# Second halves of a mix block in a fused attention and channel-mix layer: the order of y's transposition, the mixes and z's gating

## The chip, the cores and the metric

The kernel runs on the 8 cores of one Trainium2 chip, each with its own two sequences of the batch; the cores don't talk to each other. The metric is the device time of one execution on the slowest core, in microseconds (us). The engines of a core are PE (TensorE, matmuls), DVE (VectorE), ACT (ScalarE), POOL (GpSimd) and SP (SyncE, which here only issues DMAs). Each works through its own queue in order; semaphores join them.

## The reference

Two layers, each with a residual and a layer norm. The first is linear attention with 16 heads of 32, the second a channel mix:

```
x = layernorm(x + attention(x))         # q, k: rmsnorm, rope, relu; vk = v_ext^T k; res = vk q
                                        # attn = res[:-1] / (res[-1] + 1e-6); out = rmsnorm(attn @ Wout.T + bout)
x_prev = x shifted by one token         # zero at the start of a sequence
xr = mu_r * x + (1 - mu_r) * x_prev
xk = mu_k * x + (1 - mu_k) * x_prev
r = sigmoid(xr @ W_r.T)
k_act = relu(xk @ W_k.T) ** 2
x = layernorm(x + r * (k_act @ W_v.T))
```

All is float32, 16 x 1024 tokens of 512 channels; a core has 2048 tokens, that is 16 tiles of 128 tokens.

## The kernel before

**Precision.** Each large matmul is made of three: every operand is split into a high part (a rounding copy by ACT) and a low part (operand minus high part, by DVE or POOL), and PE sums high x high, high x low and low x high (`product`, L398 to 409, its matmuls at L404, L406 and L407).

**Stages.** The program runs over slots s = 0 to 32. In slots 0 to 15 tile s gets its q, k and v; from slot 9 on the attention output of tile n = s - 9 is made, and with m = s - 10 the tail of the tile before (output norm, residual, layer norm, giving y). From slot 16 on the channel mix runs in 8 blocks of two tiles, two slots to a block: block b has a first half (slot 16 + 2b) and a second half (slot 17 + 2b). Attention tiles go on beside it until slot 24, so blocks 0 to 3 and the first half of block 4 have both, and from the second half of block 4 on the mix is alone.

**What a block does.** In its first half PE makes the key product of the block (`key_product`, L495, into psum_q, 48 matmuls of 256 columns) and the receptance product of its first tile (`receptance_product`, L507, psum_k). ACT turns the key product into relu and squares (`key_act`, L774: L778, L781, L783), DVE makes its low part (`key_low`, L1095, at L1098). In the second half PE makes the value products (`value_product`, L519, psum_kv and psum_v). ACT makes the gate (`gate_of`, L788), DVE multiplies (`gated`, L1101, at L1105), POOL adds y (`z_residual`, L1357), DVE takes mean and variance (`z_stats`, L1107, at L1054 and L1056), POOL makes the inverse deviation and shift (`inverse_std`, L1322, and `mean_shift`, L1330), and ACT writes the normalised z (`z_write`, L800, at L792), which SP stores.

**The mixes.** y is needed with channels on the partitions and one token back. DVE's `y_transpose` (L1062, at L1066) transposes 32 x 32 squares of a tile into the one buffer y_blocks, after the tile before it has left that buffer (it waits for y_out). SP sends it to memory with 4 DMAs (`y_leave`, L310, at L314) and reads it back, squares put in place, with 4 for each tile (`y_return`, L316, at L328); both tiles of a block are brought back in the second half of a block ahead. In each slot SP's queue has this order: the load of a residual tile, `y_leave`, `y_return`, the store of a finished tile. ACT then makes the share of the token before, (1 - mu) * x_prev, in 8 pieces of 128 x 256 (`before_part`, L748, at L760: four for the key mix, four for the receptance mix). DVE adds mu * x to each (`mixed`, L1070, at L1086). ACT makes high parts of two pieces at a time (`mixed_high`, L763, at L772). The low parts of the key mix are DVE's (`mixed_low`, L1089, at L1093), those of the receptance mix POOL's (`mixed_low`, L1361, at L1365). The key product waits for both low parts, piece by piece.

**When the mixes are made.** The order on each engine is written out by hand in the slot loops: PE's at L589, ACT's at L874, DVE's at L1185, POOL's at L1394. `key_mix_ahead(b)` is true for blocks 5, 6 and 7: their four key mixes are made at the end of the first half of the block before. For blocks 1 to 4 they are made in the second half of the block before. The receptance mixes and all high and low parts of the key mix are always made in the second half. POOL's low parts of the receptance mix stand in the first half of the block that uses them.

## Time and profile before

| | us |
|---|---|
| three timed runs | 383.92, 384.18, 364.2 |
| their median | 383.92 |
| the profiled execution | 364.01 |
| its span, from the first to the last instruction, slowest core | 362.2 |
| spans of the eight cores | 358.8 to 362.2 |
| PE busy (share of the span) | 344.6 (95%) |
| DVE busy | 272.4 (75%) |
| ACT busy | 226.3 (62%) |
| POOL busy | 191.7 (53%) |

The shares are means over stages that differ, and a pipelined matmul counts as busy from its start to its end. Durations and waits are therefore read stage by stage from the rows that stand further down. The granted TensorE clock is 0.997 of full speed on average, and it is 1.00 in all stretches until the last matmul.

### The profile page before, as it was taken

The page shows a single profiled execution, that of the slowest core. Times are in us where ns is not written, and L with a number is a line of the kernel's source. Part 1 is how long each engine was busy: PE and PEld are TensorE (multiplying, and loading weights), DVE is VectorE, ACT ScalarE, POOL GpSimd, SP SyncE. Part 2 cuts the span into 40 slices and gives each one's busy share as a digit, 9 for nine tenths or more (in the row PEclk, how much of TensorE's full clock was granted, in tenths as well). Part 3 has the DMA queues.
Part 4 walks back from the last instruction along what each step waited for, and adds up shares of the span by engine and source line. Part 5 has one row for each costly group of instructions (what it writes and reads, how often), then busy time and mean ns, then how long its engine had stood idle before and what let it go on. Part 6 is the DMA issues. An engine that isn't in the chain of part 4 may idle for free.

```text
span 362.2 us, 6460 instructions; the slowest of 8 cores (358.8 to 362.2 us)
## 1 busy us (share of the span) xinstructions
PE 344.6 (95%) x2167; PEld 282.2 (78%) x2167; DVE 272.4 (75%) x455; ACT 226.3 (62%) x462; POOL 191.7 (53%) x295
## 2 busy tenths in 40 slices
PE   8999999999999999999999999999999997978993
PEld 5787888878677888888687898888887976766983
DVE  3768656555879878986699999999999658475634
ACT  5867566558566565654886585684874965736741
POOL 2037744444336657657663386495593864417352
PEclk9999999999999999999999999999999999999998
DMA  7996101111101231137305142423414414133011
GB/s 178 318 316 177 31 32 30 31 29 60 58 3 58 61 87 31 48 78 213 102 6 110 43 103 88 80 70 96 99 56 118 99 59 80 52 95 65 32 58 58
DMA packets 54947, 30.84 MB, mean 85 GB/s; under 512 B 35585, under 2 KB 44417, under 8 KB 54914
## 3 DMA queue, kind: packets, MB, share of 16 engines
q1 hardware_dynamic: 54914, 30.43, 31.3%
q8 instruction: 17, 0.28, 0.3%
q14 instruction: 16, 0.13, 0.1%
HBM read 22.03 MB, written 8.39 MB: 84 GB/s over the span
## 4 chain that ended last, share of the span: by engine, by line
PE 50%; DVE 20%; POOL 10%; issue 8%; ACT 6%; DMA 4%; SPq 1%; DVEq 0%; POOLq 0%; ACTq 0%
DVE area L1086 6%; PE psum_k L404 5%; PE psum_k L406 5%; PE psum_k L407 5%; PE psum_q L404 4%; PE psum_q L407 4%; PE psum_q L406 4%; PE psum_v L404 4%; PE psum_v L406 4%; PE psum_v L407 4%; POOL wa_lo L1365 3%; DVE q_prod L1018 2%; PE psum_o L404 2%; DMA y_mid<-y_blocks 2%; PE psum_o L407 2%
## 5 line engine op out<-in xcount | busy, mean ns | idle before, releaser
L1267 POOL TENSOR_TENSOR area<-area 128x256 f32<-128x256 f32 x32 | 24.1, 774 | 49.3 <-DVE area L988 49.3
L404 PE MATMUL psum_q<-wa_hi,key_hi 128*128 128x256 f32 x128 | 36.7, 287 | 6.1 <-DVE wa_lo L1093 6.1
L772 ACT ACTIVATE wa_hi<-area 128x512 fp32r<-128x512 f32 x32 | 19.6, 625 | 36.0 <-DVE area L1086 36.0
L404 PE MATMUL psum_v<-wa_hi,area_r 128*128 128x512 f32 (+1 forms) x92 | 36.9, 401 | 0.0
L406 PE MATMUL psum_q<-wa_lo,key_hi 128*128 128x256 f32 x128 | 36.2, 283 | 0.0
L407 PE MATMUL psum_q<-wa_hi,key_lo 128*128 128x256 f32 x128 | 36.2, 283 | 0.0
L406 PE MATMUL psum_v<-wa_lo,area_r 128*128 128x512 f32 (+1 forms) x92 | 35.5, 386 | 0.0
L407 PE MATMUL psum_v<-wa_hi,area_r 128*128 128x512 f32 (+1 forms) x92 | 35.4, 385 | 0.0
L1086 DVE SCALAR_TENSOR_TENSOR area<-area,mu 128x256 f32<-128x256 f32 x64 | 34.0, 586 | 0.0
L1324 POOL TENSOR_SCALAR var_eps<-mean_var 128x1 f32<-128x1 f32 x32 | 11.0, 342 | 42.9 <-DVE mean_var L1056 40.1
L1359 POOL TENSOR_TENSOR area<-area,y 128x512 f32<-128x512 f32 x15 | 20.9, 1396 | 23.1 <-DVE area L1105 23.1
L1267 POOL TENSOR_TENSOR q_ring<-area 128x256 f32<-128x256 f32 x32 | 23.9, 766 | 14.1 <-DVE area L988 14.1
L404 PEld LDWEIGHTS psum_q<-wa_hi,key_hi 128*128 128x128 f32 x128 | 24.5, 191 | 7.6 <-issue 7.5
L1319 POOL TENSOR_TENSOR h_sum<-h_sum,x_res 128x512 f32<-128x512 f32 x16 | 22.4, 1403 | 10.7 <-DVE h_sum L1049 10.7
L1098 DVE TENSOR_TENSOR area_r<-area,area_r 128x512 fp32r<-128x512 f32 x16 | 18.8, 1176 | 11.9 <-ACT area L783 11.9
L404 PE MATMUL psum_k<-wa_hi 128*128 128x512 f32 x64 | 25.3, 396 | 2.4 <-POOL wa_lo L1365 2.4
L760 ACT ACTIVATE area<-area,mu_rest 128x256 f32<-128x256 f32 x56 | 24.5, 499 | 3.8 <-DMA area<-y_mid 3.8
L404 PE MATMUL psum_k<-wa_hi,area_r 128*128 128x512 f32 x64 | 25.4, 398 | 1.1 <-DVE wa_lo L958 1.1
L404 PE MATMUL psum_o<-fold_hi,qT_hi 128*128 128x512 f32 x64 | 25.8, 403 | 0.2
L404 PE MATMUL psum_q<-wa_hi,area_r 128*128 128x512 f32 x64 | 25.4, 398 | 0.0
L406 PE MATMUL psum_o<-fold_lo,qT_hi 128*128 128x512 f32 x64 | 25.0, 390 | 0.0
L406 PE MATMUL psum_k<-wa_lo,wa_hi 128*128 128x512 f32 x64 | 25.0, 390 | 0.0
(184 smaller groups left out, 1057.1 us busy)
## 6 DMA issues: line engine op xcount, KB each, us to landing
area<-x_T SPq DMA_DIRECT2D x16, 256.0 KB, 2.9
x_res<-x SPq DMA_DIRECT2D x16, 256.0 KB, 2.9
y_mid<-y_blocks SPq DMA_DIRECT2D x64, 64.0 KB
area<-y_mid SPq DMA_DIRECT2D x64, 64.0 KB, 2.7
out<-area SPq DMA_DIRECT2D x15, 256.0 KB, 2.1
y<-w_kqv SPq DMA_DIRECT2D x8, 256.0 KB, 6.6
y<-w_ffn SPq DMA_DIRECT2D x6, 256.0 KB, 9.3
q_ring<-w_kqv SPq DMA_DIRECT2D x4, 256.0 KB, 8.2
```

The source lines that it names most:

```text
L404: nc.tensor.matmul(psum, lhs_hi(c), rhs_hi(c), start=(c == 0 and not onto), stop=False, skip_group_check=onto)
L406: nc.tensor.matmul(psum, lhs_hi(c), rhs_lo(c), start=False, stop=False, skip_group_check=onto)
L407: last = nc.tensor.matmul(psum, lhs_lo(c), rhs_hi(c), start=False, stop=(c == KC - 1), skip_group_check=onto)
L760: nc.scalar.activation((mix_k, mix_r)[i // KC][:, c], yT[:, b % 2, c, 0:BLK], ACT.Copy, scale=mu_rest[:, 1 - i // KC, c:c + 1]).then_inc(a ...
L772: nc.scalar.activation(hi[:, c:c + 2], mix[:, c:c + 2], ACT.Copy).then_inc(a_m, 1)
L1086: nc.vector.scalar_tensor_tensor(out=mix, in0=y_part, scalar=mu[:, 1 - i // KC, c:c + 1], in1=rest, op0=ALU.mult, op1=ALU.add).then_inc(d_ ...
L1098: nc.vector.tensor_tensor(uT_lo[:, 2 * i:2 * i + 2], act_u[:, i], f32(uT_hi[:, 2 * i:2 * i + 2]), ALU.subtract).then_inc(d_ul, 1)
L1267: last = nc.gpsimd.tensor_tensor(parts[0][:, :, side], parts[1][:, :, side], parts[2][:, :, 1 - side], ALU.add)
L1319: nc.gpsimd.tensor_tensor(h_sum[:, n % 2, :], h_sum[:, n % 2, :], x_res[:, n % 2, :], ALU.add) \
L1324: nc.gpsimd.tensor_scalar(var_eps[:, place, n:n + 1], mean_var[:, place, n, 1:2], LN_EPS, None, ALU.add).then_inc(eps_added, 1)
L1359: nc.gpsimd.tensor_tensor(z[:, t % 2, :], z[:, t % 2, :], y[:, t % Y_RING, :], ALU.add).then_inc(p_z, 1)
L1365: nc.gpsimd.tensor_tensor(xr_lo[:, c], mix_r[:, c], f32(xr_hi[:, c]), ALU.subtract).then_inc(p_ml, 1)
```

## The change

It moves instructions on three engines and adds and removes none; PE's and SP's own orders stay as they are.

- ACT, first half of blocks 1 to 4: the first key activation now stands ahead of the z write, as it already did in blocks 5 to 7.
- DVE, second halves: for blocks 0 to 3 the four key mixes of the next block stand directly behind the attention denominator, ahead of the statistics of h and the scaling of q; their low parts stand ahead of the gating of z; and the transposition of y is the last instruction of the second half, behind the deviation of z. For blocks 4 and 5 the transposition also goes to the end, behind low parts, gating, receptance mixes and deviation.
- POOL: for blocks 5 to 7 the low parts of the receptance mix are made in the second half of the block before, behind the residual of z and ahead of its inverse deviation.

```diff
@@ -902,14 +902,10 @@
                     if not key_mix_ahead(b):
                         mixed_high(b, 2)
                         mixed_high(b, 3)
-                    if n is None:
-                        key_act(b, 0)
-                        z_write(BT * b - 2)
-                        key_act(b, 1)
-                    else:
-                        z_write(BT * b - 2)
-                        key_act(b, 0)
-                        key_act(b, 1)
+                    key_act(b, 0)
+                    z_write(BT * b - 2)
+                    key_act(b, 1)
+                    if n is not None:
                         o_squares(n)
                     if key_mix_ahead(b + 1):
                         for i in range(KC):
@@ -1234,29 +1230,23 @@
                         q_low(n)
                         if n + 1 < TILES:
                             q_denominator(n + 1)
+                    if b + 1 < BLOCKS and not key_mix_ahead(b + 1):
+                        for i in range(KC):
+                            mixed(b + 1, i)
                     if m is not None:
                         h_stats(m)
                     if n is not None and n + 1 < TILES:
                         q_scale(n + 1)
-                    if s - Y_LAG < TILES:
-                        y_transpose(s - Y_LAG)
-                    if b + 1 < BLOCKS and not key_mix_ahead(b + 1):
-                        mixed(b + 1, 0)
-                        mixed(b + 1, 1)
-                    if n is not None:
-                        gated(BT * b)
-                    if b + 1 < BLOCKS and not key_mix_ahead(b + 1):
-                        mixed(b + 1, 2)
-                        mixed(b + 1, 3)
                     if b + 1 < BLOCKS:
                         mixed_low(b + 1, 0)
                         mixed_low(b + 1, 1)
-                    if n is None:
-                        gated(BT * b)
+                    gated(BT * b)
                     if b + 1 < BLOCKS:
                         for i in range(KC, 2 * KC):
                             mixed(b + 1, i)
                     z_stats(BT * b)
+                    if s - Y_LAG < TILES:
+                        y_transpose(s - Y_LAG)
 
         @block.gpsimd
         def _(pool):
@@ -1409,8 +1399,9 @@
                 elif b == BLOCKS:
                     inverse_std(1, LAST, d_zm, p_zv, p_zi)
                 elif not second:
-                    mixed_low(b, 0)
-                    mixed_low(b, 1)
+                    if not key_mix_ahead(b):
+                        mixed_low(b, 0)
+                        mixed_low(b, 1)
                     if m is not None:
                         residual(m)
                     if b + 1 < BLOCKS:
@@ -1433,6 +1424,9 @@
                         inverse_std(0, m, d_mv, p_ve, p_is)
                         mean_shift(0, m, p_is, p_sh)
                     z_residual(BT * b)
+                    if key_mix_ahead(b + 1):
+                        mixed_low(b + 1, 0)
+                        mixed_low(b + 1, 1)
                     if tail_tile(s + 1) is not None:
                         o_rms(tail_tile(s + 1))
                     inverse_std(1, BT * b, d_zm, p_zv, p_zi)
```

DVE, second half of block 3, from the end of the attention denominator to the end of the half, in the kernel before (y_blocks is the buffer that leaves to memory, the area with mu a mix, wa_lo a low part of the key mix, psum_kv the value product that is gated):

```order
L1030 RECIPROCAL den<-den 128x16
L1054 BN_STATS stats<-h_sum 128x6
L1056 BN_AGGR mean_var<-stats 128x2
L1037 SCALAR_TENSOR_TENSOR q_scaled<-q_ring,den 128x512
L1066 STREAM_TRANSPOSE y_blocks<-y 128x4x4x32
L1086 SCALAR_TENSOR_TENSOR area<-area,mu 128x256 x2
L1105 TENSOR_TENSOR area<-psum_kv,area 128x512
L1086 SCALAR_TENSOR_TENSOR area<-area,mu 128x256 x2
L1093 TENSOR_TENSOR wa_lo<-area,wa_hi 128x2x256 x2
L1086 SCALAR_TENSOR_TENSOR area<-area,mu 128x256 x4
L1054 BN_STATS stats<-area 128x6
L1056 BN_AGGR mean_var<-stats 128x2
```

The same stretch of the same engine in the changed kernel, whose lines are numbered 4 lower from here on:

```order
L1026 RECIPROCAL den<-den 128x16
L1082 SCALAR_TENSOR_TENSOR area<-area,mu 128x256 x4
L1050 BN_STATS stats<-h_sum 128x6
L1052 BN_AGGR mean_var<-stats 128x2
L1033 SCALAR_TENSOR_TENSOR q_scaled<-q_ring,den 128x512
L1089 TENSOR_TENSOR wa_lo<-area,wa_hi 128x2x256 x2
L1101 TENSOR_TENSOR area<-psum_kv,area 128x512
L1082 SCALAR_TENSOR_TENSOR area<-area,mu 128x256 x4
L1050 BN_STATS stats<-area 128x6
L1052 BN_AGGR mean_var<-stats 128x2
L1062 STREAM_TRANSPOSE y_blocks<-y 128x4x4x32
```

The four key mixes went to the front, the gating behind the low parts, and the transposition from before the mixes to the last place.

DVE, second half of block 4, where attention is over except for the tail of the last tile (h_sum is its sum), in the kernel before:

```order
L1049 SCALAR_TENSOR_TENSOR h_sum<-psum_o,rms,gain_o 128x512
L1054 BN_STATS stats<-h_sum 128x6
L1056 BN_AGGR mean_var<-stats 128x2
L1066 STREAM_TRANSPOSE y_blocks<-y 128x4x4x32
L1093 TENSOR_TENSOR wa_lo<-area,wa_hi 128x2x256 x2
L1105 TENSOR_TENSOR area<-psum_kv,area 128x512
L1086 SCALAR_TENSOR_TENSOR area<-area,mu 128x256 x4
L1054 BN_STATS stats<-area 128x6
L1056 BN_AGGR mean_var<-stats 128x2
```

The same stretch of DVE in the changed kernel:

```order
L1045 SCALAR_TENSOR_TENSOR h_sum<-psum_o,rms,gain_o 128x512
L1050 BN_STATS stats<-h_sum 128x6
L1052 BN_AGGR mean_var<-stats 128x2
L1089 TENSOR_TENSOR wa_lo<-area,wa_hi 128x2x256 x2
L1101 TENSOR_TENSOR area<-psum_kv,area 128x512
L1082 SCALAR_TENSOR_TENSOR area<-area,mu 128x256 x4
L1050 BN_STATS stats<-area 128x6
L1052 BN_AGGR mean_var<-stats 128x2
L1062 STREAM_TRANSPOSE y_blocks<-y 128x4x4x32
```

The transposition went behind two low parts, the gating, four mixes and the deviation.

POOL, second half of block 4 and the start of block 5's first half, in the kernel before (the area with y is the residual of z, wa_lo a low part of the receptance mix, the copy is the last token of the block before):

```order
L1359 TENSOR_TENSOR area<-area,y 128x512
L1324 TENSOR_SCALAR var_eps<-mean_var 128x1
L1327 TENSOR_TENSOR inv_std<-var_eps,half 128x1
L1332 TENSOR_SCALAR shift<-mean_var,inv_std 128x1
L1365 TENSOR_TENSOR wa_lo<-area,wa_hi 128x2x256 x2
L1345 COPY area<-area 128x4
```

The same stretch of POOL in the changed kernel:

```order
L1349 TENSOR_TENSOR area<-area,y 128x512
L1355 TENSOR_TENSOR wa_lo<-area,wa_hi 128x2x256 x2
L1314 TENSOR_SCALAR var_eps<-mean_var 128x1
L1317 TENSOR_TENSOR inv_std<-var_eps,half 128x1
L1322 TENSOR_SCALAR shift<-mean_var,inv_std 128x1
L1335 COPY area<-area 128x4
```

The two low parts went ahead of the three instructions that make the inverse deviation and the shift of z.

## Rows read from the trace of the kernel before

**Rows 1.** Stretch and length; busy PE, weight load, DVE, ACT, POOL; clock, DMA, GB/s.

```profile
230.00:254.00 24.00, 23.15 (x130) 20.09 (x128) 23.04 (x39) 15.95 (x32) 15.71 (x23) 1.00 0.35 88
...
300.00:320.00 20.00, 17.41 (x96) 14.67 (x96) 10.99 (x20) 11.97 (x23) 8.24 (x11) 1.00 0.34 79
```

**Rows 2.** PE's waits in total, longest last, and matmuls of its timeline, wait in brackets.

```profile
PE psum_q L404 <- DVE wa_lo L1093: 6.1, 5, 2.1
PE psum_k L404 <- POOL wa_lo L1365: 2.4, 2, 1.2
...
255.10 0.36 PE L404 MATMUL psum_q<-wa_hi,key_hi 128*128 128x256 f32 x1 [0.90 <-DVE wa_lo L1093]
...
300.20 0.36 PE L404 MATMUL psum_q<-wa_hi,key_hi 128*128 128x256 f32 x1 [1.46 <-DVE wa_lo L1093]
...
320.96 0.36 PE L404 MATMUL psum_q<-wa_hi,key_hi 128*128 128x256 f32 x1 [2.14 <-DVE wa_lo L1093]
...
339.47 0.28 PE L404 MATMUL psum_q<-wa_hi,key_hi 128*128 128x256 f32 x1
...
347.99 0.39 PE L404 MATMUL psum_kv<-wa_hi,area_r 128*128 128x512 f32 x1
```

**Rows 3.** DVE's timeline, second half of block 2, and the last row of block 3's.

```profile
244.88 0.75 DVE L1049 SCALAR_TENSOR_TENSOR h_sum<-psum_o,rms,gain_o 128x512 f32<-128x512 f32 x1 [0.49 <-POOL rms L1313]
...
250.46 0.70 DVE L1066 STREAM_TRANSPOSE y_blocks<-y 128x512 f32<-128x512 f32 x1
251.08 0.84 DVE L1086 SCALAR_TENSOR_TENSOR area<-area,mu 128x256 f32<-128x256 f32 x2
...
252.45 1.90 DVE L1086 SCALAR_TENSOR_TENSOR area<-area,mu 128x256 f32<-128x256 f32 x2
...
281.98 0.18 DVE L1056 BATCH_NORM_AGGREGATE mean_var<-stats 128x2 f32<-128x6 f32 x1
```

**Rows 4.** The round trip of tile 15 over the timelines of DVE, SP and ACT.

```profile
319.53 0.71 DVE L1066 STREAM_TRANSPOSE y_blocks<-y 128x512 f32<-128x512 f32 x1 [5.64 <-DMA y_mid<-y_blocks]
...
322.64 5.16 SPq L328 DMA_DIRECT2D area<-y_mid  x8
...
330.40 1.71 ACT L760 ACTIVATE area<-area,mu_rest 128x256 f32<-128x256 f32 x4 [1.06 <-DMA area<-y_mid]
```

**Rows 5.** ACT's shares for block 5, then DVE's timeline, second half of block 4.

```profile
289.03 1.70 ACT L760 ACTIVATE area<-area,mu_rest 128x256 f32<-128x256 f32 x4
...
295.32 0.69 DVE L1054 BATCH_NORM_STATS2 stats<-h_sum 128x6 f32<-128x512 f32 x1 [1.41 <-POOL h_sum L1319]
...
298.77 0.71 DVE L1066 STREAM_TRANSPOSE y_blocks<-y 128x512 f32<-128x512 f32 x1 [2.53 <-DMA y_mid<-y_blocks]
299.40 1.25 DVE L1093 TENSOR_TENSOR wa_lo<-area,wa_hi 128x512 fp32r<-128x512 f32 x2
...
301.18 2.70 DVE L1086 SCALAR_TENSOR_TENSOR area<-area,mu 128x256 f32<-128x256 f32 x4
303.79 0.68 DVE L1054 BATCH_NORM_STATS2 stats<-area 128x6 f32<-128x512 f32 x1
```

**Rows 6.** ACT's timeline behind block 6's shares: z write, second high part.

```profile
313.43 0.82 ACT L792 ACTIVATE area<-area,shift,inv_std 128x512 f32<-128x512 f32 x1 [2.55 <-POOL shift L1332]
...
315.95 0.62 ACT L772 ACTIVATE wa_hi<-area 128x512 fp32r<-128x512 f32 x1
```

**Rows 7.** Block 7: timelines of POOL, ACT and DVE between gating and value product.

```profile
342.22 0.22 POOL L1324 TENSOR_SCALAR var_eps<-mean_var 128x1 f32<-128x1 f32 x1 [1.99 <-DVE mean_var L1056]
...
343.43 3.00 POOL L1365 TENSOR_TENSOR wa_lo<-area,wa_hi 128x512 fp32r<-128x512 f32 x2
...
344.23 0.80 ACT L792 ACTIVATE area<-area,shift,inv_std 128x512 f32<-128x512 f32 x1
...
345.42 0.60 ACT L778 ACTIVATE area<-psum_q 128x512 f32<-128x512 f32 x1 [0.39 <-PE psum_q L407]
...
347.31 0.93 DVE L1098 TENSOR_TENSOR area_r<-area,area_r 128x512 fp32r<-128x512 f32 x1 [2.04 <-ACT area L783]
```

## The prediction

> **What bounds the kernel now.** I read the busy time by stretches first. From 230 to 254 us, one block's length, DVE is busy 23.04 of 24 us and PE 23.15; from 300 to 320 DVE is busy 10.99 of 20 us and PE 17.41 [rows 1]. So there are two stages: one in which attention tiles and mix blocks run together and DVE is full, and one from block 4's second half on in which no compute engine is full. Next came PE's timeline, for its waits [rows 2]. For VectorE's low part of the key mix it waits five times, 6.1 us: 1.46 us at 300.20, 2.14 us at 320.96, and three times some 0.8 to 0.9 us in the first stage, one of them at 255.10. For GpSimd's low part of the receptance mix it waits twice, 2.4 us, both in the second stage. That is 8.5 us in all: the most that the change could win if nothing took the place of these waits.
>
> Then DVE's rows. In the second half of block 2 the transposition of y stands at 250.46 in front of the mixes, with no wait; DVE's only idle time of the 24 us is 0.49 us at the half's first instruction [rows 3]. In block 4 the transposition waits 2.53 us until 298.77 for the transfer of the tile before it, and the low parts stand behind it, although their high parts were ready [rows 5]; in block 5 it waits 5.64 us until 319.53 [rows 4]. These two waits are what PE's 1.46 and 2.14 us come from.
>
> Last I read what hangs on the transposition. Its tile leaves to memory in 4 DMAs and comes back, with the tile before it, in 8, and only then can ScalarE begin the four shares of the token before (L760) of that block. Block 7 shows the whole way without cover: transposition done at 319.53 + 0.71 = 320.24, leaving issued by 322.64, coming back issued from then on for 5.16 us, ScalarE starts at 330.40 having waited for just this transfer [rows 4]. Round trip: 10.16 us.
>
> **First stage: no gain.** Blocks 0 to 3. Moving the key mixes forward makes their low parts ready some 2 us earlier and removes the 0.8 to 0.9 us wait of PE. But the DVE work of a block is the same instructions, and DVE's row is full: the first half takes as long as it takes to get from one output scaling (L1049) over ScalarE and GpSimd to the next, the second half is DVE work end to end. Two mixes beside a GpSimd addition take 1.90 us, two free ones 0.84 [rows 3]; four that begin with the addition take 2.70, as it ends before they do [rows 5]. The old order has two of the eight beside the addition, the new one four that begin with it, and four free. Sum about +0.1 us per block. The denominator's scaling is 1.7 us later (four free mixes): it ended where the transposition began, at 250.46, and now ends at about 252.2. PE wants it ahead of its key product, at about 253.6 by the old order (255.10 less the 0.90 us wait and the transposes of 0.6) and 0.9 earlier if PE runs ahead: covered. The gating is 2 us later, and its bank is wanted only by the next block: covered. Bounds: 0.5 us per block gained if the 0.49 us wait goes too, 1.0 us per block lost if the first four mixes also fall beside GpSimd (0.95 instead of 0.42 each is 2.1 us for four; an addition of 1.3 to 1.5 us covers half of them). I take 0, as GpSimd has nothing large there: it waits for the statistics. PE is 0.9 us ahead, which DVE does not follow.
>
> **What the move costs there.** The transposition of tile 11 (block 3) goes from before the mixes to after the deviation of z. In block 3 that row ends at 281.98 + 0.18 = 282.16 [rows 3]; the transposition takes the place at the end of the same work, so it is done at about 282.2, where it was done at about 275.1 (in block 2 the two places are 7 us apart: 250.46 and, 24 us before block 3's, 258.2). The leave, the return and the store behind them on SyncE's queue all move with it. 282.2 + 10.16 = 292.3: ScalarE's shares for block 5, which started at 289.03 [rows 5], start 3.3 us late. From here on the round trip is the bound, and I follow it.
>
> **Second stage, step by step.**
> - Block 5's shares at 292.3. The four mixes end 2.2 us later (1.7 us of shares and one mix), then transposition 0.62, output scaling 0.70, wait for the residual 1.41, statistics 0.8 [rows 5]: 298.0. Low parts of the key mix now follow directly: PE's key product of block 5 starts at 298.8, 1.4 us before its 300.20. The wait of 1.46 us is gone.
> - Low parts, gating, four mixes and deviation took 299.40 to 303.79 + 0.86 = 304.65, so 5.2 us [rows 5]; then the transposition, 0.7: done at 303.9 instead of 299.5. Its wait for the tile before is gone, and it is still 4.4 us late, because the work now ahead of it is longer than that wait.
> - Block 6's shares: 303.9 + 10.16 = 314.1. The old shares of block 6 ended ahead of the z write of 313.43 [rows 6].
> - From shares to products: shares 1.64, then z write, gate, first high part, two shares, up to the second high part 2.52, which takes 0.62 [rows 6]: 4.8 us; the second low part 0.69 more, and PE needs it only six matmuls (0.7 us) in. So products start at shares + 4.8 = 318.9, against 320.96: 2.1 us ahead. By its own work PE would be there at about 316 (298.8 plus the 20.76 between the two old starts, less the waits of 1.2 and 2.14 and a little drain): it waits 3 us and more instead of 2.14.
> - Tile 15: second low part ends at 314.1 + 5.5 = 319.6, then 4.8 us of gating, mixes, deviation and transposition: 324.4 against 320.24. Block 7's shares at 334.6, products at 334.6 + 4.8 = 339.4, against 339.47 in the old order, where PE did not wait. All of PE's lead is gone: term -0.1 us.
> - GpSimd's receptance low parts move ahead of the inverse deviation. The two waits of 1.2 us vanish, but what they gave is inside the round trip above. In block 7 they cost: counted from the start of its key products, gating ends at 1.3, two of the next mixes at 3.2, the high part at 3.9, both low parts (3.00 us) at 6.9, the inverse deviation and shift (342.22 to 343.43) at 8.1. Only then can the z write run, and behind it on ScalarE stands the second key activation: 347.31 - 344.23 = 3.08, less 0.39 of its wait for PE, so 2.7; low part 0.93: 11.7. PE's first value product wants it at 347.99 - 339.47 = 8.52, and 1.36 us of matmuls later: 9.9 [rows 2, 7]. Term +1.8 us. In blocks 5 and 6 a second receptance product lies between (2.7 us), and nothing is lost. Bounds: 0, if something of DVE's or PE's comes later still; 2.5, if the low parts are slowed further.
> - ScalarE in the first stage: the key activation ahead of the z write is 0.7 us earlier. In blocks 1 to 3 DVE is busy with its queue when it comes, and in block 4 the round trip comes last whatever it does. 0.
>
> Sum: -0.1 + 1.8 = +1.7 us on 362.2 us of span, and 364.0 + 1.7 = 365.7 us for the execution. The profiled execution (364.01 us) stands with the fastest of the three timed runs (364.2); the other two, and with them the median of 383.92, lie 5.4% above it. The profile shows only the lower level, so the forecast is made there.
>
> **A rule against the row.** The round trip is 10.16 us by the rows [rows 4]. The Trainium skill, page "DMA: Bandwidth & Descriptors", section "Anatomy of one DMA", has about 2.0 us fixed for a transfer issued from GpSimd plus bytes over 436 GB/s; for 64 KB that is an estimate of 2.15 us, 4.3 us there and back. By that the shares of blocks 6 and 7 would not come last. The trace does not agree: the twelve issues, one behind the other, last from 320.24 to 322.64 + 5.16 = 327.80, before the last landing. The sum above stands without this.
>
> **Rivals.**
> 1. The return stays hidden (2 in 10). If only about 6 us of the round trip count (leaving and coming back overlap better when the queue is otherwise empty), block 5's shares start at 289 as before and PE runs through: products of block 5 at about 298, then 2 x 17.35 us of PE work to block 7's at 332.7, which is 6.8 us earlier than 339.47, less the 1.8 us at the value product: 359.0. For it: PE's waits in rows 2 do name the low parts. Against: the 10.16 us are measured, and 5.16 us of them are issue alone.
> 2. Slower: the first stage stretches (14 in 100). Each return is 7 us later there too: block 4's shares can start only at 258.2 + 10.16 = 268.4. If that, and mixes that fall beside GpSimd, cost DVE 1 us in each of four blocks, everything behind is 4 us later: 369.7. It decides once ScalarE's shares begin after DVE asks for them, which in block 4 is near 273 (the old place of the mixes, 250.46 + 0.62 + 24.0 = 275.1, less the 2 us of work that now stands behind them). Against it: 268.4 leaves 4 us.
> 3. GpSimd's new place costs nothing and the round trip decides alone: 363.9. It lies inside the forecast's range.
>
> **Numbers.** Forecast 60 in 100, own range 362 to 368.5; rival 1 20, own range 356 to 361; rival 2 14, own range 367 to 373; 6 left for others. About 2% (7.3 us) is what a measurement of this kernel can tell from no change. Faster by more needs nearly all 8.5 us of waits: 0.05 from rival 1 and 0.01 from the rest. Slower by more needs 371.3: 0.04 from rival 2, 0.02 from the forecast's tail, 0.02 from the rest. The range runs from 359 to 387: its low end takes in most of rival 1, its upper end is there since two of the three runs shown lie at 384, and the same level for the changed kernel would be about 386. At the profile's own level the range would be 359 to 370.
>
> **What would show it.** Right: DVE's transposition of tile 11 ends near 282 and ScalarE's shares of blocks 5, 6 and 7 wait for the DMA and start near 292, 314 and 334; PE waits near 3 us for the key low parts of blocks 6 and 7 and 1 to 2 us at block 7's first value product; no wait for GpSimd's low parts. Wrong: shares that start without a wait for the DMA, PE's first products of block 7 before 336, or blocks 1 to 3 with a period other than 24.0 to 24.2 us.

## The result, and the profile after

Ten runs of each kernel on one chip: ratio of the changed kernel to the one before 1.0052, 95% interval [1.0033, 1.0072]. It is 0.5% slower, no difference by the bound of 2%. Each kernel's times lie at two levels some 5% apart (about 364 and 384 us before, 365 to 367 and 385 to 387 after), so the medians of all ten, 364.21 and 376.01 us, differ by how many runs fell on which level, and the ratio is taken at the lower one. The profiled execution took 367.15 us, its slowest core (core 5) a span of 365.4, where it was 364.01 and 362.2.

Lines of the changed kernel are 4 lower on PE, ACT and DVE where the change has passed: DVE's transposition L1062, mix L1082, low part L1089, gating L1101, L1094 for the low part of the key activation. POOL's low part is L1355.

The waits by groups for the kernel after, in total, times and longest (the first answers to the first of [rows 2]; the last row was 3.8, 2, 2.7 in the kernel before):

```profile
PE psum_q L404 <- DVE wa_lo L1089: 6.7, 4, 4.5
PE psum_kv L404 <- DVE area_r L1094: 1.4, 1, 1.4
...
ACT area L760 <- DMA area<-y_mid: 23.5, 7, 6.0
```

The row for POOL's low parts is gone, as the change meant. DVE's low parts cost more than before (6.7 against 6.1 us), and in fewer, longer waits. Where they stand, from PE's timeline of the kernel after:

```profile
298.60 0.36 PE L404 MATMUL psum_q<-wa_hi,key_hi 128*128 128x256 f32 x1 [1.68 <-DVE wa_lo L1089]
...
319.99 0.55 PE L404 MATMUL psum_q<-wa_hi,key_hi 128*128 128x256 f32 x1 [4.50 <-DVE wa_lo L1089]
...
339.69 0.36 PE L404 MATMUL psum_q<-wa_hi,key_hi 128*128 128x256 f32 x1 [0.26 <-DVE wa_lo L1089]
340.91 0.38 PE L404 MATMUL psum_q<-wa_hi,key_hi 128*128 128x256 f32 x1 [0.28 <-DVE wa_lo L1089]
...
351.68 0.50 PE L404 MATMUL psum_kv<-wa_hi,area_r 128*128 128x512 f32 x1 [1.37 <-DVE area_r L1094]
```

These are the starts of the key products of blocks 5, 6 and 7, a second short wait inside block 7's, and the first matmul of block 7's value product that has to wait. What the low parts wait for themselves stands on ACT, at the shares of the token before (the third row above, and ACT's timeline of the kernel after):

```profile
268.33 1.72 ACT L760 ACTIVATE area<-area,mu_rest 128x256 f32<-128x256 f32 x4 [2.00 <-DMA area<-y_mid]
...
292.07 1.71 ACT L760 ACTIVATE area<-area,mu_rest 128x256 f32<-128x256 f32 x4 [5.05 <-DMA area<-y_mid]
...
315.71 1.71 ACT L760 ACTIVATE area<-area,mu_rest 128x256 f32<-128x256 f32 x4 [5.98 <-DMA area<-y_mid]
...
335.40 1.71 ACT L760 ACTIVATE area<-area,mu_rest 128x256 f32<-128x256 f32 x4 [4.68 <-DMA area<-y_mid]
```

And where the round trips begin (kernel after, timelines of DVE and SP):

```profile
279.37 0.69 DVE L1062 STREAM_TRANSPOSE y_blocks<-y 128x512 f32<-128x512 f32 x1
...
304.06 0.69 DVE L1062 STREAM_TRANSPOSE y_blocks<-y 128x512 f32<-128x512 f32 x1
...
325.11 0.69 DVE L1062 STREAM_TRANSPOSE y_blocks<-y 128x512 f32<-128x512 f32 x1
...
280.09 2.25 SPq L314 DMA_DIRECT2D y_mid<-y_blocks  x4
282.45 6.51 SPq L328 DMA_DIRECT2D area<-y_mid  x8
```

No transposition waits for its buffer any more, but the shares wait for the transfer in all seven blocks, 23.5 us in all. From the transposition's end to the shares it is 12.0 us for tile 11 (280.06 to 292.07), 11.0 for tile 13 and 9.6 for tile 15; it was 10.16 where it could be measured before [rows 4].

Last the clock, from the windows of core 5 of the kernel after (columns as in [rows 1]):

```profile
300.00:320.00 20.00, 15.50 (x88) 13.29 (x86) 10.46 (x18) 10.36 (x20) 8.35 (x12) 0.97 0.25 54
320.00:325.00 5.00, 5.00 (x23) 5.00 (x24) 4.50 (x7) 2.95 (x6) 2.13 (x2) 0.50 0.33 107
325.00:330.00 5.00, 5.00 (x35) 4.70 (x34) 2.06 (x4) 3.52 (x7) 4.31 (x7) 0.92 0.23 58
```

Behind the 4.50 us wait the granted clock is 0.50, the lower of its two levels (1.2 of 2.4 GHz), until some way past 325. The key product of block 6 lasts 8.37 us (319.99 to 328.36), where 5.8 is usual at the full clock.

**Where the time went.** By PE's timelines, the key product of block 4 starts at 279.11 in the kernel before and 277.30 after, and the value product of block 4 at 293.13 and 291.32: the first stage is 1.8 us shorter. From there to the last matmul's start it is 63.05 us before (356.18) and 67.34 after (358.66), 4.3 us longer, and behind it another 0.7. That makes the 3.2 us between the two profiled spans. The ratio of all runs is worth 1.9 us; if the first stage gains its 1.8 us in a typical run too, the second takes some 3.7 us more there (an estimate) rather than 5.0.

### The profile page after: what moved, and what is told of

The parts are those of the page before. It is cut to its first block, busy times and chain, and to the rows that moved or that the text cites. A ratio compares the mean times of both kernels' runs of the same rounds, so it can differ in the third digit from the quotient of the medians.

```text
span 365.4 us, 6460 instructions; the slowest of 8 cores (361.6 to 365.4 us)
## 1 busy us (share of the span) xinstructions
PE 346.5 (95%) x2167; PEld 284.4 (78%) x2167; DVE 268.9 (74%) x455; ACT 226.6 (62%) x462; POOL 192.5 (53%) x295
## 4 chain that ended last, share of the span: by engine, by line
PE 42%; DVE 23%; POOL 9%; issue 8%; SPq 6%; ACT 5%; DMA 5%; DVEq 0%; POOLq 0%; ACTq 0%
DVE area L1082 8%; PE psum_k L404 4%; SPq L328 4%; PE psum_v L404 4%; PE psum_k L407 4%; PE psum_k L406 4%; PE psum_q L404 4%; PE psum_q L407 4%; PE psum_q L406 4%; PE psum_v L406 3%; PE psum_v L407 3%; DMA area<-y_mid 2%; DVE stats L1050 2%; POOL wa_lo L1355 2%; PE psum_o L404 2%
## 5 line engine op out<-in xcount | busy, mean ns | idle before, releaser
L1257 POOL TENSOR_TENSOR area<-area 128x256 f32<-128x256 f32 x32 | 24.1, 775 | 49.7 <-DVE area L984 49.7
L404 PE MATMUL psum_q<-wa_hi,key_hi 128*128 128x256 f32 x128 | 38.1, 298 | 6.7 <-DVE wa_lo L1089 6.7
L1082 DVE SCALAR_TENSOR_TENSOR area<-area,mu 128x256 f32<-128x256 f32 x64 | 34.6, 601 | 12.2 <-ACT area L760 12.2
L760 ACT ACTIVATE area<-area,mu_rest 128x256 f32<-128x256 f32 x56 | 24.5, 498 | 23.5 <-DMA area<-y_mid 23.5
L406 PE MATMUL psum_q<-wa_lo,key_hi 128*128 128x256 f32 x128 | 37.4, 292 | 0.0
L407 PE MATMUL psum_q<-wa_hi,key_lo 128*128 128x256 f32 x128 | 37.3, 291 | 0.0
L404 PEld LDWEIGHTS psum_q<-wa_hi,key_hi 128*128 128x128 f32 x128 | 25.7, 201 | 8.1 <-issue 7.6
L1094 DVE TENSOR_TENSOR area_r<-area,area_r 128x512 fp32r<-128x512 f32 x16 | 16.0, 1001 | 14.6 <-ACT area L783 14.6
L1355 POOL TENSOR_TENSOR wa_lo<-area,wa_hi 128x512 fp32r<-128x512 f32 x16 | 21.8, 1381 | 7.8 <-ACT wa_hi L772 7.8
L406 PEld LDWEIGHTS psum_q<-wa_lo,key_hi 128*128 128x128 f32 x128 | 25.7, 201 | 0.0
L407 PEld LDWEIGHTS psum_q<-wa_hi,key_lo 128*128 128x128 f32 x128 | 25.7, 201 | 0.0
```

The lines of the kernel that those rows point to most:

```text
L404: nc.tensor.matmul(psum, lhs_hi(c), rhs_hi(c), start=(c == 0 and not onto), stop=False, skip_group_check=onto)
L406: nc.tensor.matmul(psum, lhs_hi(c), rhs_lo(c), start=False, stop=False, skip_group_check=onto)
L407: last = nc.tensor.matmul(psum, lhs_lo(c), rhs_hi(c), start=False, stop=(c == KC - 1), skip_group_check=onto)
L760: nc.scalar.activation((mix_k, mix_r)[i // KC][:, c], yT[:, b % 2, c, 0:BLK], ACT.Copy, scale=mu_rest[:, 1 - i // KC, c:c + 1]).then_inc(a ...
L1082: nc.vector.scalar_tensor_tensor(out=mix, in0=y_part, scalar=mu[:, 1 - i // KC, c:c + 1], in1=rest, op0=ALU.mult, op1=ALU.add).then_inc(d_ ...
L1094: nc.vector.tensor_tensor(uT_lo[:, 2 * i:2 * i + 2], act_u[:, i], f32(uT_hi[:, 2 * i:2 * i + 2]), ALU.subtract).then_inc(d_ul, 1)
```

## The experiments

Each ratio is to the kernel before, timed beside the kernel in question. The first four kernels ran on one chip, where the kernel before took 366.4 us (median) and had a mean granted clock of 0.985; the other eight ran on another, where it took 364.2 and 364.1 us at a clock of 0.997. Ratios of the same chip can be set against each other closely, ratios of different chips only with care.

### Undoing and doing the parts

**The change with the transposition back at its old place**, ahead of the low parts, all else as changed:

```diff
                         q_scale(n + 1)
+                    if s - Y_LAG < TILES:
+                        y_transpose(s - Y_LAG)
                     if b + 1 < BLOCKS:
...
                     z_stats(BT * b)
-                    if s - Y_LAG < TILES:
-                        y_transpose(s - Y_LAG)
```

> The change, with one part undone: y's transposition stands ahead of the low parts of the key mix again, mixes and GpSimd part stay. Theory (the round trip of y, begun 5 to 7 us later, is what sets the second stage): ScalarE's shares of block 5 begin near 287 without waiting for the DMA, the 4.5 us wait of PE ahead of block 6's key product falls to 2 to 3 us, block 7's products begin near 335 instead of 339.7, and the time is 2 to 4 us below before, ratio 0.990 to 0.996. Rival (GpSimd's new place, or the mixes' new place, costs the time): ratio stays at 1.003 to 1.007.

Measured: 0.9997 [0.9986, 1.0007]. The loss is gone, but the gain I expected isn't there. So the place of the transposition costs the change its 0.5%, and the rest of the change is worth nothing in this form. Its trace shows what came last in its stead, the wait for the buffer of [rows 4] and [rows 5], now 2.27 and 5.10 us, and PE waiting 2.31 and 2.09 us behind it.

**The change without GpSimd's part** (low parts of the receptance mix back in the first half, behind which the condition `key_mix_ahead` falls away):

```diff
                 elif not second:
-                    if not key_mix_ahead(b):
-                        mixed_low(b, 0)
-                        mixed_low(b, 1)
+                    mixed_low(b, 0)
+                    mixed_low(b, 1)
...
                     z_residual(BT * b)
-                    if key_mix_ahead(b + 1):
-                        mixed_low(b + 1, 0)
-                        mixed_low(b + 1, 1)
```

> The change, with GpSimd's part undone: the receptance low parts stand in the first half again. Theory (round trip sets the second stage): PE's wait of 1.4 us at block 7's first value product goes, waits of 1 to 2.5 us ahead of the receptance products come back, the wait ahead of block 6's key product shrinks by as much, block 7's products begin where they do in the change; ratio 1.002 to 1.006. Rival (GpSimd's place costs the time): ratio 1.000 or below.

Measured: 1.0015 [1.0002, 1.0027], between my range and the rival's, against 1.0052 with it (not on this chip). PE's waits for POOL's low parts are back, three of them (1.23, 1.39 and 1.40 us), the wait at block 7's value product is gone, and so is the low clock: it is 1.00 in both stretches from 300 to 340 us. PE's idle time is cut in smaller pieces, the longest 1.69 us.

What the part costs isn't the wait at the value product, though. From block 7's key product to the last matmul this kernel takes 19.26 us and the change 18.97: the waits for POOL have taken the place of that wait. The difference stands earlier, and one piece of it is the part itself. In the second half of block 4 POOL's moved low part runs beside DVE's four receptance mixes. With the part (kernel after, DVE and POOL):

```profile
299.57 3.74 DVE L1082 SCALAR_TENSOR_TENSOR area<-area,mu 128x256 f32<-128x256 f32 x4
...
300.06 1.54 POOL L1349 TENSOR_TENSOR area<-area,y 128x512 f32<-128x512 f32 x1
301.56 1.48 POOL L1355 TENSOR_TENSOR wa_lo<-area,wa_hi 128x512 fp32r<-128x512 f32 x1
```

and without it:

```profile
300.75 2.71 DVE L1082 SCALAR_TENSOR_TENSOR area<-area,mu 128x256 f32<-128x256 f32 x4
...
301.24 1.54 POOL L1349 TENSOR_TENSOR area<-area,y 128x512 f32<-128x512 f32 x1
```

The transposition of tile 13 stands behind these mixes and comes 1.03 us later for it (11.99 us behind the start of block 5's shares instead of 10.96), and the round trip starts that much later. All four kernels that have both the late transposition and POOL's part show the mixes at 3.74 or 3.75 us; the two with the late transposition and without the part show 2.70 and 2.71. In all, the kernel without the part reaches block 7's key product 3.1 us earlier than the change, counted from block 0's: 1.03 us by the mixes, 1.06 in the first stage, where the part changes nothing, and 1.06 in the trip of tile 13, which the runs don't explain. So not all of the difference between 1.0052 and 1.0015 is shown to be the part's.

**The kernel before with the transposition last, and nothing else:**

```diff
                         q_scale(n + 1)
-                    if s - Y_LAG < TILES:
-                        y_transpose(s - Y_LAG)
...
                     z_stats(BT * b)
+                    if s - Y_LAG < TILES:
+                        y_transpose(s - Y_LAG)
```

> The kernel before, with one edit of the change: y's transposition is the last instruction of the second half. Theory (round trip): shares of blocks 5, 6, 7 wait for the DMA, block 7's products begin at 339 to 341, ratio 1.000 to 1.005. Rival (the order of mixes and low parts costs the time, and the late transposition only frees the low parts): ratio 0.990 to 0.997, as the transposition no longer holds them up by 2.5 and 5.6 us.

Measured: 1.0045 [1.0029, 1.0061]. By itself the late place costs nearly as much as the whole change. With the new order of mixes, low parts and z write beside it, it is the 1.0015 above: that order gives 0.3% back, and POOL's part takes it again. The shares wait 3.50, 7.08 and 6.25 us for the transfer in blocks 5, 6 and 7.

**Can the trip be shortened?** The change, with the return of a block's even tile issued half a block earlier, so that only 4 of the 8 return DMAs follow the last leave:

```diff
+                if not second and 1 <= b < BLOCKS - 2:
+                    y_return(BT * (b + 2))
                 if s == MIX_START or (second and 0 <= b < BLOCKS - 2):
                     for t in range(BT):
-                        y_return(BT * (b + 1 + second) + t)
+                        if b == 0 or t == 1:
+                            y_return(BT * (b + 1 + second) + t)
```

> The change, with the round trip made shorter and nothing moved on a compute engine: for blocks 3 to 7 the even tile's four return DMAs are issued in the half before, right behind its leaving, so that only four returns follow the odd tile's. Theory (the round trip of 10 to 12 us is the bound): it gets 2 to 3 us shorter, three times in a row, block 7's products begin 3 to 5 us earlier than 339.7, ratio 0.990 to 0.998. Rival (the round trip only fills time that something else sets): ratio 1.003 to 1.007.

Measured: 1.0067 [1.0046, 1.0088]: no gain, and my expectation missed clearly. SP's timeline of this kernel, and ACT's shares of block 5:

```profile
282.21 2.33 SPq L314 DMA_DIRECT2D y_mid<-y_blocks  x4
287.18 3.26 SPq L328 DMA_DIRECT2D area<-y_mid  x3
...
294.11 1.31 ACT L763 ACTIVATE area<-area,mu_rest 128x256 f32<-128x256 f32 x3 [4.96 <-DMA area<-y_mid]
```

The return of the odd tile can't be issued before the leave has landed: 287.18 - 284.54 = 2.64 us after its last issue. The even tile's 4 returns had filled just this gap, so taking them out freed nothing. The trip is a chain of issue, landing, issue and landing, 11.9 us here (and 9.4 and 10.6 for tiles 13 and 15, 0.7 us less in all three together than in the change). It also shows that the prediction's picture of twelve issues end to end was right in sum but not in kind: the queue is not full because it has much to issue, it would stand idle otherwise. The Trainium skill's rule (page "DMA: Bandwidth & Descriptors", section "Anatomy of one DMA"), which is for transfers issued from GpSimd, had given me an estimate of 2.15 us for one transfer. The 2.64 us from the last leave's issue to the return are of that size (2.71 and 2.87 for tiles 13 and 15); what the 4.3 us there and back left out are the issues on SyncE, 2.3 us for four leaves and 2.5 to 4.0 us for four returns.

### The clock

**The change with 12 matmuls that nobody reads ahead of block 6's key product** keeps PE busy in part of the 4.50 us. My text speaks of blocks 6 and 7; the kernel has these matmuls for block 6 alone, so what it says of a pad at block 7 doesn't apply:

```diff
+                    for _ in range({6: 12}.get(b, 0)):
+                        nc.tensor.matmul(psum_t[:, :], ones_r[:, 0:P], ones_r[:, :], start=True, stop=True)
                     for i in range(PAIRS):
                         key_product(b, i)
```

> The change, with 12 matmuls that nobody reads (512 columns, into psum_t, some 2.7 us) on PE ahead of the key products of blocks 6 and 7, where it stood idle. Theory A (after PE's wait of 3 to 4.5 us ahead of block 6 the granted clock is 0.5 for some us, but block 7's products begin when the round trip allows): clock 1.00 from 320 to 330, block 6's key product 5.8 instead of 8.4 us, block 7's products at most 0.3 us earlier by it, but block 7's pad pushes them back by the 2 us that it is longer than the wait there; ratio 1.005 to 1.012. Theory B (the lower clock is what the change costs): block 7's products 2 us earlier than with the change, ratio 1.000 or below.

Measured: 1.0074 [1.0054, 1.0094]. The products start at 319.98, where it was 319.99: what they wait for isn't PE's, and the remaining wait is 2.14 us; but the granted clock is still 0.66 from 320 to 325, and 0.66 again from 340 to 345. So this run didn't take the low clock away, and can't tell what it costs.

**The kernel with the early transposition, and 6 such matmuls ahead of the key products of blocks 5 and 6:**

> e1_y_early (transposition early, rest of the change kept) with 6 unread matmuls (1.4 us) ahead of the key products of blocks 5 and 6, inside PE's waits of 2.3 and 2.1 us. In e1 the clock was 0.65 and 0.57 just behind these waits and both key products took 7.3 instead of 5.8 us, and PE had no wait afterwards. Theory (the lower clock took back what the early transposition won): both key products 5.8 us, time 2 to 3 us below e1, ratio 0.991 to 0.995. Rival (the clock costs nothing, since DVE or ScalarE come last): ratio 0.999 to 1.001, as e1.

Measured: 1.0022 [1.0003, 1.0041]; I had expected a gain, and even the rival's range was lower. Here the clock is 1.00 from 300 to 340. Beside the trace of the kernel with the early transposition alone (which ran on the other chip): the key product of block 7 starts at 338.02 instead of 340.64, of which 0.97 us is from the start of the program (186.69 and 187.66 for block 0's), so it is 1.65 us earlier. And then PE's timeline of this kernel has:

```profile
321.29 0.36 PE L404 MATMUL psum_q<-wa_hi,key_hi 128*128 128x256 f32 x1 [2.07 <-DVE wa_lo L1091]
...
349.73 0.50 PE L404 MATMUL psum_kv<-wa_hi,area_r 128*128 128x512 f32 x1 [1.35 <-DVE area_r L1096]
```

The wait at the value product takes back 1.35 of the 1.65 us, and from block 0's key product to the last matmul it is 170.0 us, where it was 170.3. So in this pair the low clock stood in a place where PE would otherwise have waited; the chain over POOL, ACT and DVE in block 7 runs 11.7 us from the key product's start (349.73 - 338.02), just as forecast, and comes last as soon as PE is early enough.

### The buffer

In the old order the transposition waits for the tile before to leave y_blocks. If that is what really comes last, a second buffer must be worth something. In these kernels odd tiles from tile 13 on are transposed into q_prod, which attention no longer needs by then, and leave from there:

```diff
+        q_blocks = q_prod[:, :].rearrange("p (j x) -> p j x", j=GROUPS)
+
+        def blocks_of(t):
+            return q_blocks if t > TB + 4 and t % 2 else y_blocks[:, :, :]
...
-                need(dve, y_out, 16 * GROUPS * t)
+                last_use = t - 1 if t <= TB + 4 else t - 2
+                if t != TB + 5:
+                    need(dve, y_out[last_use % 2], 16 * GROUPS * (last_use // 2 + 1))
```

**Second buffer, the change with the early transposition:**

> e1_y_early with a second buffer for the transposed tile from tile 12 on (odd tiles use q_prod, which is free by then), so that the transposition neither waits for the tile before (2.3 and 5.1 us in e1) nor starts late. Theory (the one buffer holds up the low parts of the key mix in e1 and in the kernel before; the late place holds up the round trip in the change): low parts follow their high parts, PE's waits ahead of key products under 1 us, clock 1.00 throughout, ratio 0.982 to 0.990. Rival (PE would wait there for something else, the mixes or ScalarE): ratio 0.996 or above.

Measured: 0.9846 [0.9826, 0.9867], as expected. **Second buffer, the kernel before:**

> The kernel before with the second buffer of e8 and nothing of the change. Theory: its two waits of the transposition (2.5 and 5.6 us) go, with them PE's 1.46 and 2.14 us ahead of the key products of blocks 5 and 6; its waits for GpSimd's low parts (1.2 us each) stay or grow: ratio 0.988 to 0.993, 1 to 2 us above e8. Rival (the transposition's wait was not what held the key products up): ratio 0.998 to 1.001.

Measured: 0.9837 [0.9819, 0.9855], better than the 0.988 to 0.993 that I expected and level with the kernel above: beside the second buffer the rest of the change is worth nothing. PE's waits ahead of the key products of blocks 5 and 6 are gone, and of the 2.4 us for POOL's low parts, which I expected to stay, 0.64 are left. Both kernels are 1.6% faster, clear of no change but inside the bound of 2%. The first of them in the timelines of DVE and PE:

```profile
295.74 0.68 DVE L1069 STREAM_TRANSPOSE q_prod<-y 128x512 f32<-128x512 f32 x1
...
311.03 0.67 DVE L1069 STREAM_TRANSPOSE q_prod<-y 128x512 f32<-128x512 f32 x1
...
342.65 0.50 PE L409 MATMUL psum_kv<-wa_hi,area_r 128*128 128x512 f32 x1 [1.35 <-DVE area_r L1101]
```

Tiles 13 and 15 are transposed at 295.74 and 311.03 without a wait, where it was 298.77 and 319.53 [rows 4, 5]. What is left in the second stage is the chain of POOL's moved low parts.

**Second buffer, the change as it is, with its late transposition:**

> The change as it stands, with the second buffer for the transposed odd tiles from tile 13 on; the transposition keeps its late place, behind the deviation of z. Theory: in the changed order VectorE never waits for the buffer (its transpositions run without a wait), what comes last is the round trip that starts too late. So the second buffer should do nothing here: ratio to before 1.002 to 1.008, as the change's own 1.0052, ScalarE's shares of blocks 5, 6 and 7 still wait 4 to 6 us for the transfer. Rival: the buffer alone is worth its 1.6% in any order; then 0.984 to 0.992 and the shares wait less than 2 us.

Measured: 1.0053 [1.0033, 1.0074]: the buffer is worth nothing here, as expected. Shares of block 6 in this kernel, ACT's timeline:

```profile
314.57 0.91 ACT L765 ACTIVATE area<-area,mu_rest 128x256 f32<-128x256 f32 x2 [6.02 <-DMA area<-y_mid]
```

So the two are one bound seen from two sides. The transfer of y comes last; in the old order its start is held by the buffer, in the new one by the place in DVE's queue.

### Putting it together

**One buffer, early transposition, without GpSimd's part:**

> One buffer, transposition at its old place, key mixes early, GpSimd part left out. The kernel with the same order and the GpSimd part measured 0.9997. Theory: there VectorE's waits for the buffer come last in blocks 5 and 6 whatever GpSimd does, and the GpSimd part costs at the value product of block 7 only when PE gets there early; it had 0.33 us there. So 0.997 to 1.001. Rival: GpSimd's part is worth its 2.4 us of waits in this order; then without it 1.003 to 1.007.

Measured: 0.9987 [0.9963, 1.0011], beside 0.9997 [0.9986, 1.0007] with the GpSimd part on the other chip: as long as the buffer binds, that part is worth nothing either way. **The same with the second buffer:**

> Second buffer, transposition at its old place ahead of the mixes, key mixes early, z write between the key activations, but GpSimd's receptance low parts where they stood before (behind the inverse deviation). Theory: the 1.35 us for which PE waited at block 7's first value product with the second buffer and the change's GpSimd part goes, and at most half of it comes back as waits for GpSimd's low parts in blocks 5 to 7: ratio 0.979 to 0.984, below the 0.9846 of the same kernel with the GpSimd part. Rival: the waits for GpSimd's low parts (1.2 to 1.4 us each in the run without the GpSimd part) come back in full, 3 us and more: 0.987 to 0.993.

Measured: 0.9812 [0.9783, 0.9841], an interval that overlaps the one with GpSimd's part. The wait of 1.35 us at the value product is gone; one of 1.23 us for POOL's low part came in block 5. **And the same, but the transposition late in blocks 0 to 2:**

```diff
-                    if s - Y_LAG < TILES:
+                    if b > 2 and s - Y_LAG < TILES:
                         y_transpose(s - Y_LAG)
...
                     z_stats(BT * b)
+                    if b <= 2:
+                        y_transpose(s - Y_LAG)
```

> As the kernel before it in this call (second buffer, GpSimd part left out), but in blocks 0 to 2 the transposition stands late, behind the deviation of z, as in the change, and from block 3 on at its old place. Theory: the first stage of the changed kernel was 1.8 us shorter because of this late place there (the second half's work of VectorE ran beside less of GpSimd's), and the round trip is not what comes last in those blocks: 0.5 to 1.8 us less than the kernel with the early place throughout, ratio 0.975 to 0.982. Rival: the gain in the first stage was not from this place; then within 0.4 us of it, or slower if block 4's shares come last.

Measured: 0.9758 [0.973, 0.9787], 2.4% faster than the kernel before, the fastest kernel of the study and the only one beyond the bound of 2%. Its gain stands on DVE's row: the first output scaling (L1050) of block 4 starts at 279.89 instead of 281.55. The kernel without the late place, DVE and POOL in the second half of block 3:

```profile
268.57 0.75 DVE L1050 SCALAR_TENSOR_TENSOR h_sum<-psum_o,rms,gain_o 128x512 f32<-128x512 f32 x1 [0.49 <-POOL rms L1310]
269.24 0.68 DVE L1044 TENSOR_TENSOR qT_lo<-psum_t,qT_hi 128x512 fp32r<-128x512 f32 x1
269.83 1.82 DVE L1019 SCALAR_TENSOR_TENSOR q_prod<-q_ring,k_sum 128x512 f32<-128x512 f32 x1
...
269.82 1.29 POOL L1316 TENSOR_TENSOR h_sum<-h_sum,x_res 128x512 f32<-128x512 f32 x1
```

and the kernel with it:

```profile
267.81 0.75 DVE L1050 SCALAR_TENSOR_TENSOR h_sum<-psum_o,rms,gain_o 128x512 f32<-128x512 f32 x1 [0.49 <-POOL rms L1312]
268.47 0.68 DVE L1044 TENSOR_TENSOR qT_lo<-psum_t,qT_hi 128x512 fp32r<-128x512 f32 x1
269.07 0.68 DVE L1019 SCALAR_TENSOR_TENSOR q_prod<-q_ring,k_sum 128x512 f32<-128x512 f32 x1
...
269.61 1.30 POOL L1318 TENSOR_TENSOR h_sum<-h_sum,x_res 128x512 f32<-128x512 f32 x1 [0.51 <-DMA x_res<-x]
```

In the first POOL's addition and DVE's product begin in the same moment, and the product takes 1.82 us. In the second the addition waits 0.51 us for the residual tile, and the product, begun ahead of it, takes 0.68. The load of that tile stands behind `y_return` on SP's queue, and `y_return` behind the transposition: with the late place it is issued at 265.41, without it at 263.00 (264.90 in the changed kernel, 261.63 in the kernel before). The late transposition thus delays a load, and by luck the delay parts two instructions of which one slowed the other.

That it is this and not the place itself the halves of the blocks show, counted from one output scaling to the next: in block 1 the product takes 1.84 us in spite of the late place, and the half lasts 13.00 us against 12.98; in block 3 the transposition is at its old place in both kernels, the product takes 0.68, and the half lasts 12.08 against 12.98.

## Why the prediction was right or wrong

**The base of the figure: this step failed.** The prediction took the profiled execution (364.01 us) and the fastest of the three timed runs as its base and wrote down 365.7 us, although the median shown was 383.92; it left that median as something for the upper end of the range. Read against the median, 365.7 us is a forecast of a kernel 4.7% faster, and the change brings nothing of the kind: 1.0052 [1.0033, 1.0072]. From its own base the forecast was +1.7 us or a ratio of 1.0047, which is close, but some of its terms missed and cancelled.

**No gain in the first stage: missed.** Forecast 0. By PE's products the stage is 1.8 us shorter by block 4, by DVE's output scaling 2.1 us (279.98 instead of 282.07), and the prediction's own sign of being wrong is there: the key products of blocks 1 to 4 follow each other by 23.0, 23.8 and 23.6 us instead of 24.0 to 24.1. Of DVE's second half, 13.2 us before, 0.2 is the new order itself (12.98 in the run with the early transposition). Another 0.87 in block 2 and 0.36 in block 3 come with the product beside POOL's addition, which takes 0.68 instead of 1.82 us there; in block 1 it still takes 1.83. I had priced the mixes beside POOL and followed SP's queue for y, but not for the residual load behind it. I had bounded the gain at 0.5 us per block. PE's own lead is another matter: "PE is 0.9 us ahead, which DVE does not follow" was 2.2 us at block 4's key product even with the early transposition (91.68 us behind block 0's, where the kernel before has 93.91 and the change 92.06). It comes from the order of mixes and low parts, not from the late place; what the late place adds on DVE's row reaches PE in the second stage.

**The trip of y: right in kind, too short.** That it becomes the bound from block 5 on was right, and the kernel before with this move alone (1.0045), and the second buffer that does nothing in the changed order (1.0053), show it. The shares of blocks 5, 6 and 7 started at 292.1, 315.7 and 335.4, forecast 292.3, 314.1 and 334.6. The trip was taken as a constant 10.16 us and took 12.0, 11.0 and 9.6. Tile 11 was transposed by 280.06 instead of the forecast 282.2, so block 5's should have started near 290.2 by the forecast's sum; the longer trip gave that back. In the trip of tile 11 the eight returns took 6.51 us to issue instead of 5.16, and in the kernel with the split returns the odd tile's four alone took 4.0 us for tile 11 and 2.5 for tile 13; why is open, no run varied it.

**PE's waits ahead of the key products: missed one by one.** Forecast none for block 5 and some 3 us each for blocks 6 and 7; it was 1.68, 4.50 and 0.54. Behind the wait of 4.50 us stood the low clock, which made block 6's key product 2.6 us longer, and so PE came late to block 7's. This was not foreseen. It cost little: the products of block 7 started at 339.69 (forecast 339.4) since the shares, not PE, set that time.

**GpSimd's new place: right in block 7, wrong in block 4.** Forecast +1.8 us at block 7's value product, with PE waiting 1 to 2 us there; it waited 1.37, and the chain from the key product's start was 11.99 us to the waiting matmul, against 11.7. But the prediction went on that for blocks 5 and 6 "nothing is lost", and took low parts, gating, four mixes and deviation for block 5 at the 5.2 us of the old order. They took 6.26 (297.80 to 304.06), because the low part that POOL now makes there runs beside the four mixes: 3.74 us instead of 2.70. It is 5.23 without the part. The prediction had this very effect in its rows, 2.70 us beside one addition, and didn't ask what the moved instructions would run beside.

**The sum** came close by luck, because misses cancelled: 1.8 us gained in the first stage where the forecast had none, and some 3.7 us lost in the second where it had 1.7. Of the 2 us more, the 1.0 us of the mixes is explained, and the longer trip of tile 11 is measured but not explained.

**The rivals.** The first (return hidden) is out: the shares wait 4.7 to 6.0 us. The second (first stage stretched) has the wrong sign. The third (POOL's place free) is out by the 1.37 us and the 1.03 us. Of the 8.5 us named as the most that could be won, the 3.6 us ahead of blocks 5 and 6 weren't the low parts' own: they waited for y's transfer, and in the kernel before a second buffer alone takes them away, with most of the 2.4 us for POOL's low parts, and 1.6% of the time. The prediction had read the buffer's two waits as the source of PE's, and still priced only what the change did to them.

## What to carry to other kernels

When an engine waits for an instruction that has itself waited, follow the chain to its transfer before moving anything: here the low parts of blocks 5 and 6 looked late because of their place in the queue, but they were late by a buffer, and putting the start of the transfer last made it the bound. An instruction that starts a long transfer belongs as early as its data allow, unless other work covers it. When an instruction moves, follow everything that stands behind its DMAs on the issuing queue, other tiles' loads included, and ask what it will run beside at its new place. And give a forecast from the same base as the time that it will be compared with.

## What the runs showed of the hardware that I had not expected

- One instruction's time differs by a factor of 2.7 with half a microsecond of phase: DVE's product of 128x512 takes 1.82 us when POOL's addition of the same size starts with it, and 0.68 when it begins 0.5 us ahead of it, though the addition then starts before the product has ended. In the kernel before it took 1.82 us in the second halves of blocks 1, 2 and 3. Started within 0.01 us of each other the two can also fall the other way: in block 1 of the kernel without GpSimd's part the product (224.14) took 0.68 us and the addition (224.13) 1.85 instead of 1.29.
- DVE's four mixes of 128x256 take 1.68 us alone, 2.70 with one POOL instruction of 128x512 beside them and 3.74 with two in a row.
- After PE had waited 4.50 us the granted clock was 0.50 for 5 us of unbroken work. Shorter waits came out either way. In the kernel with the early transposition, on the first chip, it was 0.72 in the 6 us behind waits of 2.31 and 2.09 us; on the second it was 0.72 in the 6 us around block 7's key product, which follows a wait of 1.51 us (the change with the second buffer), but stayed at 1.00 behind one of 2.50 us (early transposition without GpSimd's part). In the kernel before, after waits of 1.46 and 2.14 us, it stayed at 1.00. Filling the first part of a wait with matmuls that nobody reads kept it at 1.00 in one kernel (waits left: 0.91 and 2.07 us) and not in another (2.14 us left, clock 0.66). No rule by the length of the wait comes out of these runs.
- The return of a tile is issued 2.6 to 2.9 us after the last of the 4 DMAs that take it out, and the shares start 1.8 to 3.1 us after the last return is issued; ahead of each landing stands an issue time of 2.3 us or more. So a tile that goes to memory and back takes 9.4 to 12.0 us.
